# A unit's second score tile and its exponential, placed ahead of the next unit's projection

### What does this kernel compute?

```python
def _ln(x, w, b):
    mu = jnp.mean(x, axis=-1, keepdims=True)
    var = jnp.mean(jnp.square(x - mu), axis=-1, keepdims=True)
    return (x - mu) * jax.lax.rsqrt(var + EPS) * w + b
def _fp8_linear_pertensor(x, wq, w_scale, in_scale):
    xq = _div_clamp_fp8(x, in_scale)
    return jnp.einsum('bsi,oi->bso', xq * in_scale, wq) * w_scale
def _gqa(q, k, v):
    scale = 1.0 / np.sqrt(q.shape[-1])
    scores = jnp.einsum('bsghd,btgd->bghst', q, k) * scale
    p = jax.nn.softmax(scores, axis=-1)
    return jnp.einsum('bghst,btgd->bsghd', p, v)
...
q = _ln(_fp8_linear_pertensor(ln_out, wq, ...).reshape(b, s, g, hpg, d), qln_w, qln_b)
k = _ln(_fp8_linear_pertensor(ln_out, wk, ...).reshape(b, s, g, d), kln_w, kln_b)
v = _fp8_linear_pertensor(ln_out, wv, ...).reshape(b, s, g, d)
core = _gqa(q, k, v).reshape(b, s, nh * d)
qx = _ln(_fp8_linear_pertensor(ln_out, wqx, ...).reshape(b, s, g, hpg, d), qxln_w, qxln_b)
kx, vx = jnp.split(jnp.einsum('bsi,oi->bso', cond, w_kv_x), 2, axis=-1)
kx = _ln(kx.reshape(b, sc, g, d), kxln_w, kxln_b)
xout = _gqa(qx, kx, vx).reshape(b, s, nh * d)
catq = _div_clamp_fp8(jnp.concatenate([core, xout], axis=-1), proj_smooth)
return jnp.einsum('bsi,oi->bso', catq, wproj) * (proj_in_scale * proj_w_scale)
```

### What does the change do?

In every unit but the last, the scores of attention 0, tile 1, are issued on TensorE right behind those of tile 0 and ahead of the projection of unit u + 1. On ScalarE the exponential of these scores is issued right behind that of tile 0, ahead of the squares and value copies of unit u + 1. No instruction, buffer or wait is added or removed.

```diff
@@ TensorE, loop over units
                 scores(u, 0, 0)
+                scores(u, 0, 1)
                 if (u + 1) % G == 0:
                     project(u + 1, 0)
                 project(u + 1, 1)
...
                 if step == 5:
                     turn_xq(nb)
-                scores(u, 0, 1)
                 scores(u, 1, 0)
@@ ScalarE, loop over units
                 exps(u, 0, 0)
+                exps(u, 0, 1)
                 if step == 7:
                     over_scales(nb, (0, 1))
                 if (u + 1) % G == 0:
...
                 if step == 5:
                     turned_xq(nb)
-                exps(u, 0, 1)
                 exps(u, 1, 0)
```

### What did one profiled run look like?

One profiled execution on the slowest core, in us unless ns is written; L12 is line 12 of the kernel. 1 busy time (PEld: TensorE's weight loads), 2 busy tenths in 40 slices (PEclk: granted clock), 3 DMA queues, 4 the chain that ended last, 5 costly groups with the idle time before them and its releaser, 6 DMA issues.

```text
span 708.0 us, 13489 instructions
## 1 busy us (share of the span) xinstructions
PE 623.2 (88%) x4521; PEld 496.4 (70%) x4567; DVE 552.2 (78%) x1340; ACT 421.1 (59%) x1371; POOL 274.9 (39%) x371
## 2 busy tenths in 40 slices
PE   4347989988889999999999999999899999999946
PEld 3246767766668777777777877777788787786725
DVE  7997778976677857879788669888864677769698
ACT  4246766755677736566856556657665566673631
POOL 3224663442423563433335544333333256341131
PEclk9987999998999999999999999999999999999987
DMA  8255844743472222322234223422343233320001
GB/s 268 68 181 171 305 127 143 221 156 121 110 229 111 97 98 97 98 98 98 98 112 97 98 82 109 101 97 98 98 146 108 67 124 103 98 31 1 0 1 59
DMA packets 38414, 80.09 MB, mean 113 GB/s; under 512 B 3502, under 2 KB 28746, under 8 KB 33610
## 3 DMA queue, kind: packets, MB, share of 16 engines
q1 hardware_dynamic: 38160, 79.21, 35.5%
q10 hardware_dynamic: 186, 0.02, 0.0%
HBM read 66.62 MB, written 12.60 MB: 112 GB/s over the span
## 4 chain that ended last, share of the span: by engine, by line
PE 57%; DVE 27%; issue 5%; ACT 5%; POOL 3%; DMA 2%; SPq 0%; DVEq 0%; ACTq 0%; POOLq 0%
PE bank L588 12%; PE bank L712 12%; PE bank L692 9%; PE bank L595 6%; PE bank L661 4%; PE bank L736 3%; PE bank L678 2%; DVE Cb L1755 2%; DVE nm L1740 2%; POOL rs L1318 2%; PE bank L693 1%; PE bank L726 1%; DMA WH<-wh_split 1%; DVE Cb L1770 1%; DVE Cb L1771 1%
## 5 line engine op out<-in xcount | busy, mean ns | idle before, releaser
L712 PEld LDWEIGHTS bank<-V,Pt 128*128 128x128 f32 x1024 | 126.7, 192 | 39.3 <-DVE Cb L1755 26.8
L712 PE MATMUL bank<-V,Pt 128*128 128x129 f32 x1024 | 138.0, 278 | 10.5 <-DVE Cb L1755 8.9
L1066 ACT ACTIVATE square<-bank 128x128 bf16<-128x128 f32 x372 | 98.1, 276 | 74.8 <-PE bank L588 45.3
L692 PE MATMUL bank<-QT,KTt 128*128 128x512 f32 x256 | 132.7, 600 | 2.7 <-POOL diag L1342 2.4
L1049 ACT ACTIVATE Pt<-bank 128x512 f32<-128x512 f32 x128 | 76.6, 599 | 74.6 <-remote 49.4
L1740 DVE TENSOR_REDUCE nm<-bank 128x2 f32<-128x512 f32 x128 | 82.1, 683 | 35.8 <-PE bank L678 35.7
L1318 POOL TENSOR_TENSOR rs<-ve,mhalf 128x6 f32<-128x6 f32 x64 | 94.7, 1480 | 5.3
L1342 POOL TENSOR_TENSOR diag<-identb,nm 128x512 bf16<-128x512 bf16 x64 | 67.0, 1047 | 67.3 <-DVE nm L1740 67.2
L588 PE MATMUL bank<-WQ,xq 128*128 128x256 f32 x496 | 79.0, 304 | 9.5 <-DMA WH<-wh_split 3.4
L588 PEld LDWEIGHTS bank<-WQ,xq 128*128 128x128 f32 x496 | 67.0, 196 | 21.9 <-DVE nm L1740 12.0
L1755 DVE SCALAR_TENSOR_TENSOR Cb<-bank,ro,ism 128x128 bf16<-128x128 f32 x256 | 78.1, 347 | 4.5
(11 more groups left out here) (241 smaller groups left out, 1117.2 us busy)
## 6 DMA issues: line engine op xcount, KB each, us to landing
WQ<-wq_split SPq DMA_DIRECT2D x29, 1024.0 KB, 7.7
WH<-wh_split SPq DMA_DIRECT2D x29, 384.0 KB, 8.9
ism<-smooth_inverse SPq DMA_DIRECT2D x32, 256.0 KB, 6.4
wq_split<-stage SPq DMA_DIRECT2D x6, 1024.0 KB, 4.6
wst<-in_L_xattn_wproj SPq DMA_DIRECT2D x16, 256.0 KB, 3.8
wh_split<-stageh SPq DMA_DIRECT2D x6, 384.0 KB, 4.4
wst<-in_L_xattn_wq SPq DMA_DIRECT2D x8, 256.0 KB, 4.7
wst<-in_L_xattn_wqx SPq DMA_DIRECT2D x8, 256.0 KB, 4.7
```

What stands on the lines that cost most here:

```text
L692: nc.tensor.matmul(o[:], KTt[u % 2][:, x, t * P:(t + 1) * P], QT[u % 2][:, x, :], start=True, stop=False)
L712: last = nc.tensor.matmul(o[:, h * (P + 2):h * (P + 2) + P + 1], Pt[:, x, k, h * S + t * P:h * S + (t + 1) * P], V[u % 2][:, x, k, 0:P + 1 ...
L1066: last = A(square[:, t, h], head(t, h), ACT.Square, accum_out=ss[:, t, h:h + 1])
```

### How long did it take before?

| | us |
| --- | --- |
| median of 3 runs (lowest to highest) | 708.38 (707.12 to 709.31) |
| span of the profiled execution | 708.0 |
| TensorE matmul busy | 623.2 (88%) |
| VectorE busy | 552.2 (78%) |
| ScalarE busy | 421.1 (59%) |
| GpSimd busy | 274.9 (39%) |
| chain that ended last: TensorE, VectorE | 57%, 27% |

### What was predicted before the run?

TensorE, busy 88% of the span, was taken as the bound. Filling its waits for the maxima saves 2.6 us, some is given back, leaving 1.8: 708.4 - 1.8 = 706.6 us, range 703.4 to 709.6 us.

### Faster or slower?

The kernel needs nearly the same time, 0.36% less.

| | before | after |
| --- | --- | --- |
| median of 14 runs each, interleaved, us | 707.52 | 704.43 |
| lowest to highest, us | 705.39 to 709.50 | 703.07 to 706.60 |
| span of the profiled execution, us | 708.0 | 704.1 |

The ratio after to before is 0.9964, with a 95% interval of 0.9950 to 0.9979: 2.5 us less, between 1.5 and 3.5. The two medians differ by 3.1 us, within that interval.

The account below looks back on a forecast made before the run.

Parts of the forecast that it names:

- The room, 2.6 us: TensorE's idle time ahead of the projection, waiting for VectorE's row maxima: 2.6 us in 5 waits, all expected to come off.
- The part given back, 0.8 us: Ahead of a weighted sum, TensorE arrives earlier and waits longer for VectorE's scaled outputs; 1.8 of 2.6 us left.
- the 8.9 us: TensorE's total wait for VectorE's scaled outputs ahead of weighted sums before the change, which arriving earlier would lengthen.
- The rival chain: Squares, power, normalisation, transposes after the projection start 1.08 us later; without room in half the units, 712 us; slower: 0.14.
- ScalarE: Busy 59% of the span; the second exponential moves to where ScalarE waits for the projection, so nothing was counted.
- The chance of the sign: Whole kernel's time: 0.38 for faster by over 0.3%, 0.48 for within 0.3%, 0.14 for slower.

### Why was the prediction right?

The prediction said 706.6 us, 1.8 us less than before, in a range of 703.4 to 709.6 us; the kernel takes 704.43 us against 707.52, 2.5 us less by the ratio of 0.9964 (0.9950 to 0.9979).

A unit below is one batch and one group of two heads; there are 32, and the change is made in 31.

**The cause.** The second pair of score matmuls fills the time in which TensorE waited for VectorE's row maxima before it could write the next unit's projection. Made only in the seven of 31 units that waited there, the change took 705.73 us against 708.22 (ratio 0.9960, 0.9945 to 0.9976), 2.8 us less; made only in the other 24, it took 707.12 us (0.9993, 0.9981 to 1.0006). With the maxima made 0.95 us later in every unit, the old order took 20.6 us more than before and the new one 10.0 us more, and TensorE's wait for the maxima was 17.8 us in the old order and 1.1 us in the new.

**The room, 2.6 us.** The prediction took it from the wait of the projection for the maxima, 5 waits of at most 0.9 us, each shorter than the 1.08 us of a score pair. All five are gone in the trace after, and the last exponentials of units 11, 19 and 29 step 0.6, 0.6 and 0.9 us forward. The mechanism is right and the room was larger than counted. From the first scores of a unit to its projection it is 0.89 us where nothing waits; in units 11, 12, 13, 19, 20, 21 and 29 of the kernel before it was 1.60, 1.32, 1.14, 1.60, 1.32, 1.14 and 1.91 us, 3.8 us more in all. In the kernel after it is 1.96 us in each of them, the 0.89 us and the added pair. Why three of them were so late can be read in the timeline: a reciprocal of 1.74 us, or the statistics of the last layer (3 us), stands ahead of the maxima on VectorE.

**The part given back, 0.8 us.** The prediction said that TensorE arrives earlier and so waits longer for VectorE's scaled outputs, and took 0.8 us off for it, a figure that it did not work out. This happens. With the change in the seven units alone, the trace gains 2.3 us from the end of unit 10 on, where the projections had been 3.8 us late, so 1.5 us did not come through. Behind unit 11 one such wait can be read on TensorE's weight loads for the weighted sum (waits of these loads are not in the 8.9 us), in the kernel before and then in the kernel after:

```profile
299.07 1.08 PEld L712 LDWEIGHTS bank<-V,Pt 128*128 128x128 f32 x8 [0.33 <-DVE Cb L1755]
```

```profile
299.20 0.97 PEld L712 LDWEIGHTS bank<-V,Pt 128*128 128x128 f32 x8 [0.70 <-DVE Cb L1755]
```

Of the 0.6 us gained at the last exponential of unit 11, 0.4 us is left at the first scores of unit 12. That all of the 1.5 us went this way was not traced. So room and loss were both taken too small, 2.6 and 0.8 us against 3.8 and 1.5 in the traces, and the errors partly cancel in their difference: 1.8 against 2.3 us in that trace, and 2.8 us (1.7 to 3.9) in the medians. The sum of TensorE's waits for these outputs does not show the loss: it fell from 8.9 to 7.1 us, because a wait of 1.55 us in unit 16 went away for another reason, and waits in unit 2, in the part that differs between executions, were 1.2 us shorter.

**What the prediction did not have.** In unit 16 two VectorE operations had taken 2.71 us beside two GpSimd subtractions, and took 0.88 us once the subtractions started behind them, which moved the next unit's end 1.1 us forward. It is an effect of order in time and not of the wait for the maxima; it came with the change in that unit and stayed away without. Since the change in the other units as a whole measured only 0.5 us less, with an interval that holds zero, its share in the time is not settled. In the pair of traces the steps from unit 10 on sum to 3.9 us, this one included, and the runs measure 2.5 us (1.5 to 3.5); that the forecast of 1.8 us lies as near as it does is in part luck.

**The rival chain.** The prediction named as the strongest danger that squares, power, normalisation and transposes of the next unit start 1.08 us later. It did not come true: the time did not rise, and TensorE's wait at these transposes is 4.1 us in one place before and after. In unit 18 of the kernel after the lines read:

```profile
423.01 1.32 POOL L1318 TENSOR_TENSOR rs<-ve,mhalf 128x6 f32<-128x6 f32 x1
...
425.71 0.68 DVE L1720 TENSOR_TENSOR Qn<-bank,rs 128x512 f32<-128x512 f32 x1
...
426.84 1.47 PE L661 MATMUL bank<-ident,Qn 128*128 128x128 f32 x12
```

In this trace unit 18 stands 1.65 us ahead of the kernel before, where the power ran from 423.92 to 425.68 and the normalisation began at 427.35. With these 1.65 us added back, the projection starts 1.08 us later, as the prediction said, but the power starts only 0.74 us later and ends only 0.30 us later, and the normalisation begins at the same time, held by VectorE's other work as the prediction said. The power itself is shorter, 1.32 us instead of 1.76. Before, it started 0.11 us into VectorE's subtraction in L1771; after, behind its end:

```profile
423.82 0.69 DVE L1771 TENSOR_TENSOR Cb<-Cb,Ce 128x1024 bf16<-128x1024 bf16 x1
```

```profile
422.17 0.69 DVE L1771 TENSOR_TENSOR Cb<-Cb,Ce 128x1024 bf16<-128x1024 bf16 x1
```

The chain would have had room without this: 0.74 us and the old 1.76 us end at 426.42, ahead of 427.35.

**ScalarE.** The prediction counted nothing for the exponential because it moves along. That is right, and the exponential has to move: with the scores moved and the exponential left behind the value copies the kernel took 714.81 us against 708.22 (ratio 1.0088), TensorE waiting 13.2 us in 25 places for it, though ScalarE is busy only 58% of the span there.

**The chance of the sign.** The prediction gave 0.38 to a gain over 0.3% and 0.48 to none. The gain of 0.36% lies just beyond, and its interval, 0.21 to 0.50%, reaches to both sides of 0.3%, so which of the two chances came true is not clear of the noise.

### What carries over to other kernels?

Work that is ready can stand ahead of a wait and fill it, the whole of it if the work is at least as long. What that is worth is at most the sum of the idle time at that very wait, not the engine's idle share, less what comes back at the next wait: with the maxima made later in every unit, 16.7 us of wait were filled and 10.6 us gained. By the measured times, the gain came from the units that had the wait. Move the consumer along with the producer, even on an engine with idle time: left in its place, the exponential turned 2.5 us less into 6.2 us more. Moving the late work out of the way instead can cost more than the wait, where that work had been filling idle time of its own engine: with VectorE's long work put behind the maxima, the kernel took 5.2 us more.

### What did the runs show of the hardware?

Two VectorE operations of 256 elements with two SBUF inputs each took 0.88 us inside the span of GpSimd's power, and 2.71 us beside two GpSimd subtractions of which the first had started 0.03 us ahead; each then ended 0.29 us behind a subtraction. GpSimd is held up too. GpSimd's power took 1.32 to 1.33 us in 34 of 64 cases in the kernel before, and 1.76 to 1.77 us in the 16 that started 0.11 us into a VectorE subtraction of two SBUF tiles (L1771). In the kernel after, one such start is left, and the power takes 87.6 us in all instead of 94.7. The end of a tuned unit can hang on such a coincidence. The Trainium skill says of this pair of engines, in "Trainium Architecture — The Big Picture", section "What this means for kernel authors", that their port pair is the one point of contention on the engines' side of SBUF; the delays on either engine fit that, and the power that held nothing up shows that an overlap alone is not enough.

Two executions whose order is the same over the first eleven units stood 2.47 us apart at the end of unit 10. A difference of two traces below that is to be read only where steps repeat in several units or in several kernels, and the medians decide the rest.
